# The per-batch M products of a linear-attention layer in split fp16, later, with two K features made by halves

## The diff under test

The M products become fp16: kv is multiplied by a constant, 2^-12, and split into a high part (ScalarE) and a low part (GpSimd); Wo is loaded through a staging buffer and split in four pieces in tiles 20 to 23. Batch 0's M jobs move from tiles 22 and 24 to 24 and 30; those of batches 1 and 2 move from the first stage into the late stage. The K features of tiles 25 and 31 are made by halves, and K products 26 and 32 wait for each half by itself. The very first K tile finishes its left half before the right one. The four small stores of k_sum become one.

```diff
-        GUESTS = {20: ("kv", 0, 0), 22: ("m", 0, 0), 24: ("m", 0, 1), 27: ("q", 0), 33: ("q", 1),
-                  36: ("kv", 1, 0), 38: ("m", 1, 0), 40: ("m", 1, 1), 44: ("q", 2), 49: ("q", 3),
-                  52: ("kv", 2, 0), 54: ("m", 2, 0), 56: ("m", 2, 1)}
+        GUESTS = {20: ("kv", 0, 0), 24: ("m", 0, 0), 27: ("q", 0), 30: ("m", 0, 1), 33: ("q", 1),
+                  36: ("kv", 1, 0), 44: ("q", 2), 49: ("q", 3), 52: ("kv", 2, 0)}
...
-        LATE = {7: ("kv", B - 1, 0), 26: ("m", B - 1, 0), 29: ("m", B - 1, 1)}
+        LATE = {7: ("kv", B - 1, 0), 13: ("m", 1, 0), 16: ("m", 1, 1), 19: ("m", 2, 0), 22: ("m", 2, 1),
+                26: ("m", 3, 0), 29: ("m", 3, 1)}
...
-        SPLIT_AT = {n: PIECES[4 + i] for i, n in enumerate((5, 6, 7, 8, 9, 10, 11, 12, 13, 14, 15, 18))}
+        SPLIT_AT = {n: PIECES[4 + i] for i, n in enumerate((5, 6, 7, 8, 9, 10, 11, 12, 13, 14, 15, 18, 20, 21, 22, 23))}
...
+        HALVED_K = (25, 31)
...
             def m_job(b, i):
-                pe.wait_ge(chain_free, through("kv", b, 0))
+                pe.wait_ge(kv_lo, b + 1)
                 for qq in range(2):
-                    for s in range(2):
-                        for side in range(2):
-                            slot = 4 * s + 2 * i + qq
-                            own = slice(side * DH, (side + 1) * DH)
-                            mm = pe.matmul(m_half(b, i, side, qq)[s * DH:(s + 1) * DH, :],
-                                           kvT[own, b % 2, slot * DH:(slot + 1) * DH], wo[own, slot, :],
-                                           start=True, stop=True)
+                    for k, (left, right) in enumerate(PRODUCTS):
+                        for s in range(2):
+                            for side in range(2):
+                                slot = 4 * s + 2 * i + qq
+                                own = slice(side * DH, (side + 1) * DH)
+                                mm = pe.matmul(m_half(b, i, side, qq)[s * DH:(s + 1) * DH, :],
+                                               kv_at(b, left)[own, slot * DH:(slot + 1) * DH], wo[own, right, slot, :],
+                                               start=(k == 0), stop=(k == len(PRODUCTS) - 1), skip_group_check=True)
...
+            def k_neg_exp_halves(n):
+                act.wait_ge(k_proj, n + 1)
+                act.wait_ge(k_lo, k_done(n - 4))
+                act.wait_ge(k_added, n - 3)
+                for half in range(2):
+                    neg_part(k_place(n)[:, half_of(half)], k_feat(n)[:, half_of(half)], k_neg)
+                    exp_part(k_feat(n)[:, half_of(half)], k_neg, k_exp, k_elu_done(n) - 1 + half)
...
+            def kv_hi_part(b):
+                act.wait_ge(chain_free, through("kv", b, 0))
+                act.activation(kv_at(b, HI), kvT[:, :], ACT.Copy).then_inc(kv_hi, 1)
...
+            def k_elu_halves(n):
+                for half in range(2):
+                    dve.wait_ge(k_exp, k_elu_done(n) - 1 + half)
+                    elu_plus_one(k_place(n)[:, half_of(half)], k_feat(n)[:, half_of(half)]).then_inc(k_elu, 1)
...
+            def kv_lo_part(b):
+                pool.wait_ge(kv_hi, b + 1)
+                pool.tensor_tensor(kv_at(b, LO), kvT[:, :], kv_at(b, HI), ALU.subtract).then_inc(kv_lo, 1)
+
             for n in range(TILES):
                 add_k(n)
+                if kv_guest(n, 3) is not None:
+                    kv_lo_part(kv_guest(n, 3))
```

More of the change, by code:

```diff
@@ L28 @@
 M_SCALE = 64.0
+KV_SCALE = 2.0 ** -12
+WO_SCALE = 16.0
 def spike_thresholds(beta=0.9, threshold=1.0, steps=5):
@@ L109, in build @@
         x2 = sb("x2", [P, 8 * D], F32)
-        wo = sb("wo", [P, PAIRS, D], F32)
+        wo = sb("wo", [P, 2, PAIRS, D], F16)
         wv = sb("wv", [P, C2, HD], F32)
@@ L113, in build @@
         xn2T = sb("xn2T", [P, 4, 2 * C2, 2 * P], F16)
-        kvT = sb("kvT", [P, 2, HALF], F32)
+        kvT = sb("kvT", [P, HALF], F32)
+        kv_even = sb("kv_even", [P, 2, HALF], F16)
         h_f = sb("h_f", [P, 4, HALF], F32)
@@ L174, in build @@
         chain_free = sem("chain_free")
+        kv_hi, kv_lo = sem("kv_hi"), sem("kv_lo")
         m_hi = sem("m_hi")
@@ L237, in k_done, with k_elu_done @@
             return n + 2
+        HALVED_K = (25, 31)
+        def k_elu_done(n):
+            return k_done(n) + sum(u <= n for u in HALVED_K)
         CENTRED = 4
@@ L278, in build, with m_jobs, kv_guest, kv_at @@
         M_JOBS = 2
-        def in_order(b):
-            return [("kv", b, 0)] + [("m", b, i) for i in range(M_JOBS)]
-        JOBS = [job for b in range(B) for job in in_order(b)]
-        GUESTS = {20: ("kv", 0, 0), 22: ("m", 0, 0), 24: ("m", 0, 1), 27: ("q", 0), 33: ("q", 1),
-                  36: ("kv", 1, 0), 38: ("m", 1, 0), 40: ("m", 1, 1), 44: ("q", 2), 49: ("q", 3),
-                  52: ("kv", 2, 0), 54: ("m", 2, 0), 56: ("m", 2, 1)}
+        def m_jobs(b):
+            return [("m", b, i) for i in range(M_JOBS)]
+        JOBS = [("kv", 0, 0), *m_jobs(0), ("kv", 1, 0), ("kv", 2, 0), ("kv", 3, 0), *m_jobs(1), *m_jobs(2), *m_jobs(3)]
+        GUESTS = {20: ("kv", 0, 0), 24: ("m", 0, 0), 27: ("q", 0), 30: ("m", 0, 1), 33: ("q", 1),
+                  36: ("kv", 1, 0), 44: ("q", 2), 49: ("q", 3), 52: ("kv", 2, 0)}
+        KS_LOADS = {26: 0, 42: 1, 58: 2}
+        def kv_guest(n, back):
+            kind, *which = GUESTS.get(n - back, (None,))
+            return which[0] if kind == "kv" else None
+        def kv_at(b, part):
+            if b == 1:
+                place = m_all[:, 2 * 2 * PAIRS * D:2 * 2 * PAIRS * D + 2 * HALF]
+            elif b == 3:
+                place = wk[:, HI, 0, :]
+            else:
+                place = kv_even[:, :, :].rearrange("p h n -> p (h n)")
+            return place[:, part * HALF:(part + 1) * HALF]
         Q_GUESTS = {guest[1]: n for n, guest in GUESTS.items() if guest[0] == "q"}
@@ L304, in build @@
                 USERS.append(GUESTS[n])
-        LATE = {7: ("kv", B - 1, 0), 26: ("m", B - 1, 0), 29: ("m", B - 1, 1)}
+        LATE = {7: ("kv", B - 1, 0), 13: ("m", 1, 0), 16: ("m", 1, 1), 19: ("m", 2, 0), 22: ("m", 2, 1),
+                26: ("m", 3, 0), 29: ("m", 3, 1)}
+        LAST_KV = 20
         for n in range(EARLY, TILES):
@@ L324, in wait_slot @@
                 if kind == "k":
-                    eng.wait_ge(k_elu, k_done(which[0]))
+                    eng.wait_ge(k_elu, k_elu_done(which[0]))
                 elif kind == "q":
@@ L391, in build @@
                  "proj": (PROJ_SCALE, 1, [wnat[:, 1, part, :] for part in (HI, LO)]),
-                 "q": (QK_SCALE, 2, [flat(wq, part) for part in (HI, LO)])}
-        PIECES = [("k", i) for i in (0, 2, 1, 3)] + [(w, i) for w in ("fc", "proj", "q") for i in range(4)]
-        SPLIT_AT = {n: PIECES[4 + i] for i, n in enumerate((5, 6, 7, 8, 9, 10, 11, 12, 13, 14, 15, 18))}
+                 "q": (QK_SCALE, 2, [flat(wq, part) for part in (HI, LO)]),
+                 "o": (WO_SCALE, 3, [flat(wo, part) for part in (HI, LO)])}
+        PIECES = [("k", i) for i in (0, 2, 1, 3)] + [(w, i) for w in ("fc", "proj", "q", "o") for i in range(4)]
+        SPLIT_AT = {n: PIECES[4 + i] for i, n in enumerate((5, 6, 7, 8, 9, 10, 11, 12, 13, 14, 15, 18, 20, 21, 22, 23))}
         def split_of(w, i):
@@ L420, in load_piece @@
                 elif w == "o":
-                    dst = wo[side * DH:(side + 1) * DH, four, :]
+                    dst = stage[:, SPLIT[w][1], :].rearrange("p (q d) -> p q d", d=D)[side * DH:(side + 1) * DH, four, :]
+                    if i == 0:
+                        sp.wait_ge(w_split, 4)
                 else:
@@ L451, in store_ks @@
                 sp.wait_ge(ks_taken, b + 1)
[L452 to L455, removed]
+                sp.dma_start(ks_rows[b, :].rearrange("(j a r) -> a j r", a=4, r=32),
+                             krow[0:P:32, :].rearrange("p (j r) -> p j r", r=32)).then_inc(ks_stored[b], 16)
             def load_ks(b):
                 sp.wait_ge(w_turned[b], 64)
-                sp.wait_ge(ks_stored[b], 64)
+                sp.wait_ge(ks_stored[b], 16)
                 sp.dma_start(ks_at(b), ks_rows[b, :].partition_broadcast(P)).then_inc(ks_loaded[b], 16)
@@ L512, in _ @@
                     turn_weight(1, (n - 22) // 4, (n - 22) % 4, wpT)
[L513 to L516, removed]
+                if kv_guest(n, 3) is not None:
+                    store_ks(kv_guest(n, 3))
+                if n in KS_LOADS:
+                    load_ks(KS_LOADS[n])
                 if n == 34:
@@ L611, in _, with project @@
         def _(pe):
-            def project(place, xT_tile, w):
+            def project(place, xT_tile, w, free=()):
                 for half in range(2):
                     n = 0
+                    if free:
+                        pe.wait_ge(*free[half])
                     for c2 in range(C2):
@@ L626, in first_k_tile @@
                 pe.wait_ge(xnT_ready[0], 16)
```

(57 more changed lines are left out.)

## What the kernel has to compute

```python
x = L0_attn_x                                   # (4, 2048, 256)
# attention, 16 heads of 64, on n = layernorm(x)
q = elu(n @ Wq) + 1;  k = elu(n @ Wk) + 1;  v = n @ Wv
k_sum = k.sum(over the rows of a batch)
z  = einsum('bhnd,bhd->bhn', q, k_sum) + 1e-6
kv = einsum('bhnd,bhne->bhde', k, v)
x  = x + (einsum('bhnd,bhde->bhne', q, kv) / z) @ Wo + bo
# feed-forward on n = layernorm(x)
h = square(relu(n @ W_fc.T));  y = h @ W_proj.T
x = x + (spikes counted over 5 steps of a leaky unit driven by y) / 5
```

## The kernel as it stood

| what | value |
|---|---|
| time, median of 3 runs | 1036.11 us (1035.65 to 1036.47) |
| the profiled execution | 1036.43 us, span 1034.6 us |
| TensorE (PE) busy | 1026.2 us, 99% of the span |
| VectorE (DVE) busy | 873.8 us, 84% |
| ScalarE (ACT) busy | 737.3 us, 71% |
| GpSimd (POOL) busy | 654.7 us, 63% |
| the chain that ended last | 97% PE |
| PE waits in all | 3.7 us, 2.9 of it for the first load |
| the M products (L696), 128 instructions | 8.8 us busy |

### One profiled run, no edit

One profiled execution on the slowest core, in us unless ns is written; L12 is line 12 of the kernel. 1 busy time (PEld: TensorE's weight loads), 2 busy tenths in 40 slices (PEclk: granted clock), 3 DMA queues, 4 the chain that ended last, 5 costly groups with the idle time before them and its releaser, 6 DMA issues.

```text
span 1034.6 us, 19797 instructions
## 1 busy us (share of the span) xinstructions
PE 1026.2 (99%) x6999; PEld 653.0 (63%) x6999; DVE 873.8 (84%) x1871; ACT 737.3 (71%) x1216; POOL 654.7 (63%) x410
## 2 busy tenths in 40 slices
PE   8999999999999999999999999999999999999998
PEld 4444444444444467777777767777777777777887
DVE  7899887898888699888888888888888888888875
ACT  8888677778768758676666767676767676676664
POOL 1444434455345488777778676878777777777835
PEclk9999999999999999999999999999999999999999
DMA  4546553225323545454454454455444444544441
GB/s 132 148 127 145 121 122 88 77 63 122 87 69 82 122 76 113 93 107 99 96 128 108 82 105 95 105 106 98 97 108 108 93 103 107 108 93 93 78 80 45
DMA packets 265284, 104.24 MB, mean 101 GB/s; under 512 B 219360, under 2 KB 262624, under 8 KB 265184
## 3 DMA queue, kind: packets, MB, share of 16 engines
q1 hardware_dynamic: 265040, 102.90, 44.7%
q10 hardware_dynamic: 144, 0.07, 0.0%
HBM read 33.69 MB, written 16.79 MB: 49 GB/s over the span
## 4 chain that ended last, share of the span: by engine, by line
PE 97%; DMA 1%; DVE 1%; ACT 1%; issue 0%; ACTq 0%; DVEq 0%
PE proj L619 31%; PE acc L784 16%; PE acc L820 16%; PE acc L662 15%; PE acc L759 8%; PE acc L768 4%; PE acc L761 4%; PE proj L696 1%; PE proj L684 1%; DMA xT<-xnat 1%; ACT feat L879 0%; PE acc L633 0%; PE proj L673 0%; DMA x_t<-in_L_attn_x_dram 0%; ACT feat L875 0%
## 5 line engine op out<-in xcount | busy, mean ns | idle before, releaser
L875 ACT ACTIVATE feat<-proj 128x1024 f32<-128x1024 f32 x123 | 125.7, 1022 | 193.7 <-PE proj L619 193.7
L1555 POOL TENSOR_TENSOR qT<-qT,feat 128x1024 f32<-128x1024 f32 x60 | 142.4, 2373 | 174.8 <-DVE xnat L1186 151.3
L1590 POOL TENSOR_TENSOR h<-h_f,h 128x512 f16<-128x512 f32 x128 | 148.8, 1183 | 159.2 <-ACT h L1052 159.2
L784 PE MATMUL acc<-xn2T,wfcT 128*128 128x256 f16 x1536 | 178.0, 273 | 0.0
L820 PE MATMUL acc<-wpT,h 128*128 128x256 f16 (+1 forms) x1560 | 177.9, 271 | 0.1
L662 PE MATMUL acc<-feat,xnat 128*128 128x512 f16 x768 | 176.2, 379 | 0.0
L619 PE MATMUL proj<-wk,xT 128*128 128x512 f16 x756 | 173.3, 379 | 0.7 <-DMA xT<-xnat 0.4
L784 PEld LDWEIGHTS acc<-xn2T,wfcT 128*128 128x128 f16 x1536 | 150.3, 98 | 28.9
L1561 POOL TENSOR_TENSOR feat<-feat,rz 128x1024 f32<-128x1024 f32 x60 | 165.8, 2764 | 2.8 <-DVE rz L1293 2.8
L619 PE MATMUL proj<-wq,xT 128*128 128x512 f16 x720 | 165.2, 379 | 0.0
L820 PEld LDWEIGHTS acc<-wpT,h 128*128 128x128 f16 x1560 | 150.6, 98 | 22.7 <-issue 0.3
(11 more groups left out here) (106 smaller groups left out, 1317.9 us busy)
## 6 DMA issues: line engine op xcount, KB each, us to landing
x_t<-in_L_attn_x_dram SPq DMA_DIRECT2D x128, 128.0 KB, 2.3
xT_spill<-xT SPq DMA_DIRECT2D x64, 128.0 KB, 2.0
out_dram<-out_t SPq DMA_DIRECT2D x63, 128.0 KB, 2.1
xT<-xT_spill SPq DMA_DIRECT2D x60, 128.0 KB, 2.3
ks_all<-ks_rows SPq DMA_DIRECT2D x4, 512.0 KB, 4.5
qT<-feat SPq DMA_TRANSPOSE x120, 3.1
m_all<-in_L_attn_Wk_dram SPq DMA_DIRECT2D x4, 256.0 KB, 4.3
xT<-xnat SPq DMA_TRANSPOSE x64, 2.4
```

What stands on the lines that cost most here:

```text
L784: mm = pe.matmul(acc[:, 2 + g % 2, f % 2 * 2 * P:(f % 2 + 1) * 2 * P], wfcT[:, left, f * C2 + c2, :], xn2T[:, pair % 4, right * C2 + c2, : ...
L1555: pool.tensor_tensor(kacc[:, b % 2, :], kacc[:, b % 2, :], k_feat(n), ALU.add).then_inc(k_added, 1)
L1590: pool.tensor_tensor(lo, h_f[:, k % 4, :], hi, ALU.subtract).then_inc(h_lo, 1)
```

## A guess before measuring

The prediction took TensorE to bound the kernel where the change acts. From 1036.1 us it took off 3.2 us for shorter M jobs and added 0.4 us of wait: 1033.3 us, range 1031.4 to 1035.8.

## On the chip

New time over old: 0.9986, so close to no change.

The changed kernel takes 1034.88 us (median of 20 runs, 1034.48 to 1035.34), the kernel before 1036.32 us in the same comparison: 1.44 us less, ratio 0.9986 with a 95% interval of 0.998 to 0.9993.

The account below looks back on a forecast made before the run.

Parts of the forecast that it names:

- The saving per M job: M jobs on TensorE: 24 f16 products in about 0.8 us, about 0.4 us saved a job, 3.2 us in all.
- The wait for kv: Before batch 0's M job at 143.03 us: GpSimd's low part of kv, pushed later by weight splits, costs 0.4 us.
- The halves: K product after batch 0's M job: it starts on the first half, so the M job's saving counts there too.
- the two terms that were too favourable: On TensorE: 3.2 us saved by the M jobs, and only 0.4 us lost waiting for kv's low part.
- The way to slower: Late stage: VectorE can't hold four moved jobs' 1.65 us steps, TensorE waits 6.6 us, about 1039.9 us; slower: chance 0.10.

## Afterwards

### Why the direction was right and the gain half as large

**The main cause.** The kernel is 1.44 us faster because eight M jobs on the busy TensorE became shorter, and not more than that because batch 0's first M job newly waits 1.23 us for the low part of kv. With that part made ahead of GpSimd's K addition in batch 0, and nothing else changed, the kernel took 1033.44 us, 1.44 us less, and the wait was gone. I had predicted 1033.3 us (range 1031.4 to 1035.8): 3.2 us saved by the M jobs and 0.4 us lost to that wait. The time lies in the range, but the gain came out at 0.14%, so not over 0.2%, which I had held the likeliest, but within it (a chance of 0.28).

**The sum, as measured.** M jobs: 6 x 1.12 + 2 x 1.02 before, 8 x 0.78 after, so 2.52 us saved. First K tile: 0.47 us, by the run with its new order alone (a median whose interval reaches past zero). Wait for kv: 1.23 us lost. That is 1.76 us; 1.44 were measured. In the changed kernel's trace a K product also starts 0.31 us late in batch 2, which is as much as the difference. With kv early in batch 0 the same sum without the wait is 2.99 us, and that kernel was 2.89 us faster, though the small loss in batch 2 stands in its trace too, with 0.29 us. With f32 products in the new order it is 0.47 + (8.76 - 8 x 1.03) = 0.99 us, and 1.13 were measured.

**The saving per M job: right in kind, a little too large.** I expected 0.8 us for a job of 24 f16 products and 0.4 us saved. The job is 0.78 us, but I had set it against 1.2 us, which counts 0.09 us ahead of the old job's own start: the twelve products ahead of it, from 128.77 us at 0.216 us each, are through at 131.36, and it starts at 131.45. The new job has the same 0.09 us ahead of it where nothing holds it up (with kv early, 139.75 + 2.59 = 142.34 against 142.43). By starts the old step was 1.12 us in the first stage and 1.02 in the late one, so the saving is 0.34 and 0.24 us, 2.5 us instead of 3.2. A price should be taken between two starts, and once in each stage. That the four 64x64 quadrants overlap held: 24 products at 0.108 us would be 2.6 us in series and took 0.78, 3.3 at a time. The Trainium skill, "TensorEngine Tiling (Array Packing)", section "The Solution", says that the array can be split into four independent 64x64 tiles; the trace agrees, with 3.3 instead of the full four.

**The wait for kv: the step that failed by size.** I named it and put 0.4 us; it was 1.23. I had set the low part's end, estimated at 142.6 us, against the M job at 143.03 us in the old timeline, 0.4 us to spare, and let the weight splits on VectorE turn that into 0.4 us of wait. On the old timeline GpSimd's K addition, which the low part stands behind, started 1.28 us ahead of the start of the G products before the job (139.06 against 140.34 us); after the change it started 0.36 us behind it (139.84 against 139.48). So it moved by 1.64 us against TensorE, and 1.64 less the 0.4 to spare is the wait. The chain of waits of the changed kernel shows by what: ScalarE's kv copy and a Wo split (0.62 and 0.52 us of the chain) and VectorE's Wo split (0.60 us), all ahead of the step that GpSimd waits for. The kernel with the new order but f32 products has neither the copy nor the splits, and there the K addition starts 1.29 us ahead, as before. I had counted VectorE's split alone, as a push of unknown size, and ScalarE's two steps not at all.

**The halves.** I held K features made by halves needed for batch 0's saving: whole ones would turn a shorter M job into a wait. That held in full. With whole features and kv early it is 1.13 and 1.12 us from the start of batch 0's two M jobs to the next product, as with the longer f32 job before, and the kernel took 1034.95 us, 0.86 us more than with halves. In the changed kernel only tile 31's halves count: made whole there too, the kernel took 1035.20 us, 0.32 us more; at tile 25 the wait for kv gives the features time.

**What the sum left out.** The first K tile's new order isn't in the prediction's sum, though the change lists it. By finishing its left half first it brings the second tile's features 0.51 us earlier and removes a wait of TensorE of 0.33 us, at 19.7 us, for these features. That this gain offsets a part of the two terms that were too favourable is luck.

**The way to slower.** VectorE in the late stage was to be overrun by four moved M jobs. It went from 155.95 to 162.03 us of 180 (the window from 400 to 580 us), and TensorE stayed busy for all 180.00 us.

**What stays open.** The sums leave 0.1 to 0.3 us. Part is the start: in the traces the first K product began between 8.87 us and 9.87 us, as the first transposed tile landed, and what stands behind it moves along: in the changed kernel it began 0.69 us later than in the one with whole features, and both of batch 0's M jobs came 0.70 us later. The two traces in which it began latest (9.87 and 9.78 us) are those whose execution was longer than the median of its kernel by most (0.46 and 0.82 us). In the one trace of the kernel before, another transposed tile landed 4.46 us after its issue at 337.00 us, and the K product that waits for it started 0.52 us late; with the first tile's order alone changed, the trace shows no such wait there. How often it occurs, and so how much of the 0.47 us it is, no run tells. I haven't run anything that holds either still.

### What to carry to other kernels

On an engine that is busy throughout, a shorter product is worth its whole step, start to start; then look at every input that the shorter or moved job newly needs, and follow each one's chain through the steps that stand ahead of it on the other engines, with all that the change inserts there. A small producer behind a long step that waits for something else is late by that step: here one line's place on GpSimd was as much as the whole gain (1.44 us). And move only the one that is late: with all three batches' low parts moved the kernel took 1034.09 us, which gave back 0.65 us of it.

### What the runs showed of the hardware

Steps of GpSimd and VectorE that overlap can stretch each other: with batch 1's low part made ahead of the K addition, GpSimd's 128x512 subtraction took 2.13 instead of 1.20 us, and VectorE's 128x256 subtraction 1.37 instead of 0.41 us. The Trainium skill, "SBUF — State Buffer", section "SBUF: two separate sides", says that the two share one port pair as an exclusive lock, which an instruction of VectorE with two SBUF inputs takes, and that the other engine blocks meanwhile. The trace agrees: VectorE's 128x1024 subtraction ended at 230.97 us, GpSimd's step at 231.98, VectorE's next one at 232.26, 1.01 and 0.28 us apart, as if each had run only once the one before it was through (alone the two take 1.20 and 0.41 us).

Eight f32 products of 64x64 on 256 columns took 1.02 to 1.03 us in four quadrants, and 24 f16 products 0.78 us: three times the products in three quarters of the time.
